# Row sums of own blocks behind the strip's sum, row sums of strip 3 shared with sweep 2, turns as transposes

## What was changed

`LATER` has strip 3 as well, so its blocks right of the diagonal (16 units) are added to the row sums in sweep 2. The four additions of a strip's own block and the fold stood ahead of, or around, `take_first_sum(s)`; for all strips but the first they now stand in `end_post`, behind the strip's product. A turn is four transposes of 128 x 128, each over the vectors of two tiles, and no longer eight matmuls with the identity.

```diff
--- before.py
+++ after.py
@@ -84,7 +84,7 @@
 HELD = (0, 1, 2, 3, 7)
 
 
-LATER = (2, 1, 0)
+LATER = (3, 2, 1, 0)
 
 
 def between(T, k, unit, post, turn):
@@ -757,11 +757,9 @@
                     upto(post_ended, T)
                     upto(tanh_ready, 2 * s)
                 for t in range(NT // 2):
-                    for c in range(2):
-                        last = nc.tensor.matmul(turn_ps[c * D:(c + 1) * D, t * P:(t + 1) * P],
-                                                vecs[:, (k - 1) % 2, i * NT + 2 * t + c, :],
-                                                ident[:, :], start=True, stop=True,
-                                                skip_group_check=True)
+                    pair = vecs[:, (k - 1) % 2, i * NT + 2 * t:i * NT + 2 * t + 2, :]
+                    last = nc.tensor.transpose(turn_ps[:, t * P:(t + 1) * P],
+                                               pair.rearrange("p c d -> p (c d)"), ident[:, :])
                 last.then_inc(turned, 1)
 
             def degrees():
@@ -963,6 +961,10 @@
                 nc.vector.tensor_tensor(term, pairs_ps, term, ALU.add).then_inc(post_ended, 1)
                 if s > 1:
                     keep_first(s)
+                if s > 0:
+                    for q in range(NQ):
+                        add_rows(("own", 1, s, s, q))
+                    fold_rows(T - 1 + s)
 
             def take_first_sum(s):
 
@@ -1104,13 +1106,13 @@
 
             def unit_1(kind, k, s, u, q):
                 key = (kind, k, s, u, q)
-                if kind == "own":
+                if kind == "own" and s > 0:
+                    if q == NQ - 1:
+                        take_first_sum(s)
+                elif kind == "own":
                     add_rows(key)
                     if q == NQ - 1:
-                        if s > 0:
-                            take_first_sum(s)
-                        if s < T - 1:
-                            fold_rows(sum_of(key))
+                        fold_rows(0)
                 elif kind == "column":
                     add_rows(key)
                     if q == NQ - 1:
@@ -1151,7 +1153,6 @@
                     keep(k, T - 1)
                 if k == 1:
                     end_post(1, T - 1)
-                    fold_rows(sum_of(("own", 1, T - 1, T - 1, 0)))
                 fold("diag", k, T - 3, T - 3)
                 fold("diag", k, T - 1, T - 1)
                 fold("diag", k, T - 2, T - 2)
```

## The program it belongs to

```python
# layer 0: two hops
x = user_embs
for k in range(2):
    agg = adj @ x
    x = jnp.tanh(jnp.concatenate([agg, x], axis=1) @ W[k])
# layer 1: one product, Ax = adj @ h
# layer 2: three products with adj * adj, each with weights and a bias
# layer 3
a = g_adj + jnp.eye(n)
deg = a.sum(axis=1)
dinv = jnp.where(deg > 0, deg ** (-0.5), 0.0)
out = (dinv[:, None] * a * dinv[None, :] @ g_data) @ W
# in front of each layer: h = max(layernorm(x), 0); behind it: x = x + layer(h)
```

## Where the time went without the edit

| | before |
|---|---|
| time, median of 3 runs (lowest, highest) | 3195.32 us (3193.35, 3195.65) |
| the profiled execution: time, span of the core | 3196.12 us, 3194.3 us |
| TensorE busy | 3157.9 us, 99% of the span |
| VectorE busy | 1014.1 us, 32% |
| ScalarE busy | 1117.5 us, 35% |
| DMA, mean over the span | 363 GB/s |
| row addition (L1031) | 236 times, 2291 ns each |
| loads from the matrix into slots | 1080 times 1024 KB, 8.0 us from issue to landing (median) |
| chain of waits, by engine | TensorE 94%, VectorE 2%, DMA 2%, ScalarE 2% |

### One profiled run, no edit

The page is one execution under the profiler, slowest core; times in us unless marked ns, Lnnn a source line. Parts: engine busy times, 40 slices in busy tenths (PEclk is TensorE's granted clock), DMA queues, the critical chain, the costliest instruction groups (busy, mean ns, idle before and its releaser), DMA issues.

```text
span 3194.3 us, 37696 instructions
## 1 busy us (share of the span) xinstructions
PE 3157.9 (99%) x16546; PEld 1084.2 (34%) x16546; DVE 1014.1 (32%) x1573; ACT 1117.5 (35%) x895; POOL 28.6 (1%) x68
## 2 busy tenths in 40 slices
PE   7999999999999999999999999999999999999999
PEld 3333333333333333333333333333333333333333
DVE  2733889873247755211110000000000131110103
ACT  6100000000000005555586665576565433333330
POOL 0000000000000000000000000000000000000000
PEclk9999999999999999999999999999999999999999
DMA  9999999989877899988899988899898999999999
GB/s 405 421 366 421 421 413 405 355 316 368 333 287 327 338 331 397 337 330 329 304 377 356 347 335 307 309 397 356 328 330 303 357 396 417 407 410 401 401 408 393
DMA packets 160293, 1160.87 MB, mean 363 GB/s; under 512 B 17792, under 2 KB 18304, under 8 KB 19072
## 3 DMA queue, kind: packets, MB, share of 16 engines
q1 hardware_dynamic: 158544, 1153.77, 92.5%
q10 hardware_dynamic: 1584, 4.69, 0.4%
HBM read 1156.28 MB, written 2.10 MB: 363 GB/s over the span
## 4 chain that ended last, share of the span: by engine, by line
PE 94%; DVE 2%; DMA 2%; ACT 2%; issue 0%; DVEq 0%; ACTq 0%
PE shared_ps L666 69%; PE sum_ps L713 14%; PE shared_ps L713 7%; PE shared_ps L692 2%; DVE slots L1031 2%; DMA slots<-adj_units 2%; PE sum_ps L692 1%; ACT vecs L509 1%; PE post_ps L795 1%; ACT partial L509 0%; DMA resid<-x_rows 0%; PE post_ps L761 0%; PE post_ps L835 0%; PE post_ps L781 0%; ACT slots L607 0%
## 5 line engine op out<-in xcount | busy, mean ns | idle before, releaser
L666 PE MATMUL shared_ps<-slots,vecs 128*64 128x512 f32 x10256 | 2223.0, 593 | 1.3 <-ACT slots L607 0.7
L607 ACT ACTIVATE slots<-slots 128x2048 f32<-128x2048 f32 x541 | 1027.4, 1909 | 879.8 <-PE shared_ps L666 549.0
L666 PEld LDWEIGHTS shared_ps<-slots,vecs 128*64 128x64 f32 x10256 | 734.1, 137 | 1446.5 <-issue 1437.1
L1031 DVE TENSOR_TENSOR slots<-slots 128x2048 f32<-128x2048 f32 x236 | 540.8, 2291 | 110.8 <-DMA slots<-adj_units 88.8
L713 PE MATMUL sum_ps<-slots,vecs 128*64 128x512 f32 x2000 | 441.5, 593 | 0.0
L1009 DVE TENSOR_TENSOR sum_sb<-shared_ps,partial 128x512 f32<-128x512 f32 x35 | 24.2, 692 | 1062.1 <-PE shared_ps L666 1062.1
L713 PE MATMUL shared_ps<-slots,vecs 128*64 128x512 f32 x1432 | 317.6, 594 | 5.4 <-DMA slots<-adj_units 4.4
L1000 DVE TENSOR_TENSOR partial<-sum_ps,partial 128x512 f32<-128x512 f32 x59 | 40.8, 691 | 626.0 <-PE sum_ps L713 465.6
L713 PEld LDWEIGHTS sum_ps<-slots,vecs 128*64 128x64 f32 x2000 | 142.7, 137 | 278.9 <-issue 277.4
L577 ACT ACTIVATE vecs<-partial 128x256 f32<-128x256 f32 x16 | 5.8, 409 | 513.5 <-DVE partial L963 513.5
L713 PEld LDWEIGHTS shared_ps<-slots,vecs 128*64 128x64 f32 x1432 | 103.3, 137 | 205.4 <-issue 186.4
(11 more groups left out here) (92 smaller groups left out, 626.6 us busy)
## 6 DMA issues: line engine op xcount, KB each, us to landing
slots<-adj_units SPq DMA_DIRECT2D x1080, 1024.0 KB, 8.0
partial<-adj_units SPq DMA_DIRECT2D x17, 1024.0 KB, 10.3
vecs<-adj_units SPq DMA_DIRECT2D x3, 1024.0 KB, 27.9
resid<-x_rows ACTq DMA_DIRECT2D x1, 1536.0 KB, 10.5
out_rows<-resid ACTq DMA_DIRECT2D x1, 1280.0 KB, 4.6
out_rows<-resid ACTq DMA_DIRECT2D x3, 256.0 KB, 4.8
weights<-w_pairs ACTq DMA_DIRECT2D x1, 384.0 KB, 3.8
resid<-x_rows ACTq DMA_DIRECT2D x1, 256.0 KB, 4.3
```

Source lines behind the costliest of these rows:

```text
L607: nc.scalar.activation(slot, slot, ACT.Square).then_inc(squared, 1)
L666: last = nc.tensor.matmul(to[i * D:(i + 1) * D, g, :], vecs[:, (k - 1 + g) % 2, col * NT + 2 * q + b, :], slot[:, b, i * BANK:(i + 1) * BA ...
L1031: nc.vector.tensor_tensor(row_sums[:, :, :], first, slot, ALU.add).then_inc(rows_added, 1)
```

## Expected

The prediction took TensorE as the bound, busy 99% of the span, with the DMA engines as second limit. It summed 3195.3 - 10.8 - 3.2 + 1 = 3182.3 us, said 3183, range 3179 to 3188.

## Measured

About level: a run takes 0.2% less time than it did.

| | before | after |
|---|---|---|
| time, median of 19 runs each | 3194.70 us (3193.33 to 3196.13) | 3188.28 us (3186.92 to 3190.49) |
| the profiled execution: time, span | 3196.12 us, 3194.3 us | 3187.64 us, 3185.8 us |
| TensorE busy | 3157.9 us | 3151.6 us |
| row additions in slots | 236 | 235 |
| DMA, mean over the span | 363 GB/s | 364 GB/s |

The ratio to the kernel before is 0.998, with a 95% interval of 0.9973 to 0.9987: faster by 6.4 us, about half of what was forecast.

What follows compares the result with a forecast made beforehand.

Steps and rivals of the forecast that it cites:

- The hole at strip 3 of sweep 1: Strips 3 and 4, sweep 1: product waits 7.9 us for the sum, plus 2.4 and about 0.5 at low clock: 10.8 us back.
- I take 1 us for short waits: Strip 4, sweep 1: earlier TensorE eats into landed units; loads 70 us against some 76 us of work; 1 us lost.
- the sum's rounding up by 0.7 us: End of the forecast: the terms sum to 3182.3 us, and the forecast said 3183.
- The strongest way to slower: Own blocks' slots of strips 4 to 6 freed some 10 us later; three strips lose about 8 us each; slower 0.04.
- The turns: Three turns of sweep 1 and eight of sweep 2, 0.59 us instead of 0.88 each: 3.2 us gained.
- The additions in sweep 2: 15 additions, 34.4 us, fit into a 64 us stretch of sweep 2 where VectorE is busy for 13.3 us.

## Review

### Why half of the gain came

The prediction was 3183 us, with a range of 3179 to 3188; the time is 3188.28. The direction was right, and so was the size of the hole that the change closes. Two terms of the sum were mis-sized: the waits that the change brings, which is the main cause, and the gain of the turns.

The kernel is faster because TensorE no longer waits at strip 3 of sweep 1 for a sum that VectorE makes late. It gains only half because, in its new place, the work on own block 2 holds the slots of strip 3's first units: the queue of loads waits 26.4 us for one of them, and TensorE lacks units for 5.3 us some 40 us later.

- **The hole at strip 3 of sweep 1.** The forecast: VectorE's row additions hold up the sums of strips 3 and 4 for 7.9 us, the clock falls behind that, and 10.8 us come back in all. The size was right. From the end of strip 2's product with the weights to the end of strip 4's the kernel before took 474.52 - 317.77 = 156.8 us; with the own additions in front again and the two other parts of the change kept, it took 464.40 - 317.63 = 146.8 us, 10.0 less, and 0.7 us of waiting for the sum of strip 4 was left in it. So the hole was worth 10.7 us. In the changed kernel the same stretch took 468.33 - 317.03 = 151.3 us, only 5.5 less.
- **The step that failed: "I take 1 us for short waits".** The forecast put 1 us on a TensorE that comes earlier and finds less landed ahead. It is 5.3 us, and this is the main cause of the shortfall. The forecast held loads against work in strip 4 (70 us against 76) and took only the bandwidth into account. The tight strip is strip 3: 28 loads, 70 us, against 69.7 us of TensorE's work, so nothing lost there can be caught up. And the order of the change lost something there: behind the product of strip 2, VectorE now adds own block 2 and folds before it adds the first units of strip 3. The slot of that strip's first unit is free at 334.1 us, 18 us after TensorE was done with it; the queue of loads waits 26.4 us (12.9 before), and the DMA engines move 46 GB/s from 330 to 335 us. From 372 us on TensorE waits for each unit, and strip 3 takes 75.0 us. With the own additions put back in front for strip 2 alone, the dip is gone, strip 3 takes 382.67 - 312.42 = 70.3 us, and the kernel takes 3183.23 us. That this is the forecast time is in part luck: the turns brought 1.8 us less than forecast, and that was made up for by 1 us forecast for waits, of which 0.6 were found, by the sum's rounding up by 0.7 us, and by a median of the kernel before that is 0.8 us lower in these runs than the one forecast from.
- **The strongest way to slower** in the forecast was this kind of mechanism: the own blocks of strips 4 to 6 free their slots only behind the product, the queue of loads runs dry each time, and three strips lose 8 us each. It had the wrong slots and the wrong strip. What came late were the slots of the next strip's first units, since VectorE works in order. Behind own block 3 the queue ran nearly dry as well (153 GB/s for 5 us in the kernel with own block 2 in front), and TensorE had no gap in strip 4, which has 6.5 us more work than loads.
- **Which part removed the wait.** The forecast gave it to both parts together. With the order alone the kernel took 3189.61 us, 4.9 less than before: own block 2's four additions moved into 9.07 us in which VectorE had been idle. The 1.4 us of the turns off that give 3188.2, the changed kernel's time, so in the changed kernel the additions moved to sweep 2 bring nothing over the order. With the own additions back in front and the sharing and the turns kept (3184.30 us), the sharing closes the hole without the dip.
- **The turns.** The forecast was that eleven turns on the chain take 0.59 us in place of 0.88, 3.2 us in all. Alone they gave 1.4 us by the medians, with an interval of 0.9986 to 1.0005 that includes no change. The turn itself is 0.29 us shorter, but the 16 matmul records behind it take 3.58 us where they took 3.43, so a turn gives 0.14 us: 1.1 us for the eight of sweep 2. What the three in sweep 1 give can't be told from the start's variation: the product of strip 1 starts at 249.65 us in the profile of the kernel with the own additions in front and at 249.26 in that of the turns alone, and the code up to there is the same.
- **The additions in sweep 2** fit in, as forecast. In the 64 us of sweep 2 in which VectorE had been busy for 13.3 us, it is now busy for 46.1, and it stands idle for 7.11 us ahead of the strip's sum, waiting for TensorE (the stretch 842 to 906 us of the changed kernel: length, TensorE, its weight loads, VectorE, ScalarE, GpSimd, clock, DMA share, GB/s):

```profile
842.00:906.00 64.00, 64.00 (x386) 22.17 (x380) 46.09 (x57) 1.25 (x3) 0.00 (x0) 1.00 0.75 303
```

The sum with the measured terms: 3194.7 - 10.7 + 5.3 - 1.4 = 3187.9 us, against 3188.28.

Left open: why the matmuls behind the four transposes take 0.15 us longer. The sharing with sweep 2 was not run by itself.

### What to carry to other kernels

An engine that works in order and also frees buffers has two deadlines: what the critical path waits for, and what the load queue waits for. When work is moved behind the one, look at which buffers' release stands behind it now, and compare loads with work in the stretch right after, not in the mean. A hole in the transfers cost time here only where the stretch had no more work than loads (69.7 us against 70, and not at 76.5 against 70); before taking work out of an engine, also look for its idle time, since moving four operations into 9 us of idle did here what taking 16 out was meant to do.

### What the runs showed of the hardware

- The loads are issued one after the other, so one slot that stayed held kept all behind it waiting: for 26.4 us in the changed kernel. What was in flight lasted until about 330 us, so that the DMA engines stood nearly still (share 0.11) for only 5 of them. A wait of 12.9 us on the same slot, in the kernel before, left the share at 1.01 or more.
- A 128 x 128 transpose in f32 shows as one matmul record of 273 ns, the median; four in a row take 0.59 us on the chain. The 16 records of the eight matmuls that they replace are of 273 ns too and take 0.88 us, so the length of a record doesn't tell the two apart, the time on the chain does. The Trainium skill, "TensorE: Matmul & The Clock Gate", section "Part 4: PE-mode transpose", gives about 275 ns for a bf16 one inside a kernel; the f32 records here are as long.
- Behind 7 us of waiting the granted clock was 0.50 in the stretch from 390 to 395 us of the kernel before (the lower of its two levels, 1.2 GHz), and 48 matmul records took 12.88 us in place of 10.45. Without the wait it was 1.00 in the stretch from 390 to 395 us of the kernel after.
